# One list of 64 heads for the last attention, its maxima spread over heads 0 to 11 and its output projected between later heads

## The diff under test

The last attention becomes one list of 64 heads on each engine. The first scores of a batch are issued during head 13 of the batch before. The maxima of the next batch go one behind each of heads 0 to 11, through one PSUM bank (bank 0), since bank 1 now takes the turned output. The output is turned chunk by chunk behind heads 9 to 15 and head 0 of the next batch, and projected one head later each. The residual and the statistics of the layer norm of a batch move to head 2 of the next batch, its scaling to head 4, its transpose to head 6. In the last batch the router and the gates move up by a few heads, and only the last two chunks' projections stand behind head 63.

```diff
@@ -718,6 +718,10 @@
 
             return () if b == B - 1 else (MAX_LATE if l == 1 else MAX_DENSE).get(t, ())
 
+        def max_banks(l, b):
+
+            return 1 if l == 3 and b else 2
+
         def pe_max(pe, l, b, j):
 
             s = L[l]
@@ -725,10 +729,11 @@
             h0, n = GROUPS[g]
             if j == 0:
                 pe.wait_ge(N["xh"], turn_of(2 * l, b) + 1)
-            if j >= 2:
-                pe.wait_ge(s["mx"], b * 12 + j - 1)
+            nb = max_banks(l, b)
+            if j >= nb:
+                pe.wait_ge(s["mx"], b * 12 + j + 1 - nb)
             xq = xh[:, b, 128 * q:128 * q + 128]
-            o = bank(j % 2, n * KC)
+            o = bank(j % nb, n * KC)
             last = nc.tensor.matmul(o, xq, Mh[:, b, h0:h0 + n, :].rearrange("p h k -> p (h k)"), start=True, stop=l != 1)
             if l == 1:
                 nc.tensor.matmul(o, mpart[0][:, 128 * q:128 * q + 128], selq[b][:, h0 * KC:(h0 + n) * KC], start=False, stop=False)
@@ -743,62 +748,99 @@
             q, g = divmod(j, 3)
             h0, n = GROUPS[g]
             dve.wait_ge(s["mxp"], b * 12 + j + 1)
-            nc.vector.tensor_reduce(mx[:, q, h0:h0 + n], bank(j % 2, n * KC).rearrange("p (h k) -> p h k", h=n),
+            nc.vector.tensor_reduce(mx[:, q, h0:h0 + n], bank(j % max_banks(l, b), n * KC).rearrange("p (h k) -> p h k", h=n),
                                     AX, ALU.max).then_inc(s["mx"], 1)
 
         def ahead(m, nx):
 
             return m["b"] < B - 1
 
-        def pe_attn(pe, l, b, m, nx):
-            s = L[l]
-            pe_shift(pe, s, b)
-            pe.wait_ge(Z["nmT"], s["zb"] + b + 1)
-            pe.wait_ge(N["xl"], turn_of(2 * l, b) + 1)
-
-            def scores(h):
-                if h >= 3:
-
-                    pe.wait_ge(s["ex"], b * 16 + h - 2)
-                o = bank(2 + h % 3, S, KC)
+        def norm3(b):
+
+            return norms(6, b)[0]
+
+        def pe_attn3(pe):
+            s = L[3]
+            U3 = B * 16
+
+            def scores(u):
+                b, h = divmod(u, 16)
+                if h == 0:
+                    pe.wait_ge(Z["nmT"], s["zb"] + b + 1)
+                    pe.wait_ge(N["xl"], turn_of(6, b) + 1)
+                if u >= 3:
+                    pe.wait_ge(s["ex"], u - 2)
+                o = bank(2 + u % 3, S, KC)
                 mh, ml = Mh[:, b, h, :], Ml[:, b, h, :]
                 nc.tensor.matmul(o, mh, xh[:, b, :], start=True, stop=False)
                 nc.tensor.matmul(o, mh, xl[:, b, :], start=False, stop=False)
                 nc.tensor.matmul(o, ml, xh[:, b, :], start=False, stop=False)
                 nc.tensor.matmul(o, sel0[:, h:h + 1].to_broadcast([128, KC]), nmT[:], start=False, stop=True).then_inc(s["sT"], 1)
 
-            def values(h):
-                pe.wait_ge(s["pl"], b * 16 + h + 1)
-                d1 = DIM[l] + 1
-                vh, vl_ = vslice(l, b, h)
+            def values(u):
+                b, h = divmod(u, 16)
+                pe.wait_ge(s["pl"], u + 1)
+                if u >= 2:
+                    pe.wait_ge(s["on"], u - 1)
+                vh, vl_ = vslice(3, b, h)
                 for q in range(QT):
-                    if h >= 2 and q == 0:
-                        pe.wait_ge(s["on"], b * 16 + h - 1)
-                    o = bank(5 + h % 2, d1, off=q * d1)
-                    ph, pl = Ph[h % 3][0:KC, 128 * q:128 * q + 128], Pl[h % 3][0:KC, 128 * q:128 * q + 128]
+                    o = bank(5 + u % 2, 65, off=65 * q)
+                    ph, pl = Ph[u % 3][0:KC, 128 * q:128 * q + 128], Pl[u % 3][0:KC, 128 * q:128 * q + 128]
                     nc.tensor.matmul(o, ph, vh, start=True, stop=False)
                     nc.tensor.matmul(o, ph, vl_, start=False, stop=False)
                     last = nc.tensor.matmul(o, pl, vh, start=False, stop=True)
                 last.then_inc(s["pv"], 1)
 
-            for h in range(3):
-                scores(h)
-            for h in range(16):
-                if h < 13:
-                    scores(h + 3)
-                if ahead(m, nx):
-                    for j in MAX_STEPS.get(h, ()):
-                        pe_max(pe, l, b + 1, j)
-                values(h)
-                if h == 5 and nx:
-                    pe_norm(pe, nx)
-                if h == 10 and b == B - 1:
+            def turn(k):
+                b, c = divmod(k, 8)
+                pe.wait_ge(s["on"], 16 * b + 2 * c + 2)
+                if k >= 1:
+                    pe.wait_ge(Z["at"], s["cb"] + k)
+                for q in range(QT):
+                    last = nc.tensor.transpose(bank(1, 128, off=128 * q), attn[:, q, 128 * c:128 * c + 128], identf[:])
+                last.then_inc(Z["atp"], 1)
+
+            def project(k):
+                b, c = divmod(k, 8)
+                if c == 0:
+                    pe.wait_ge(N["xt"], turned[0])
+                    if b == B - 1:
+                        pe.wait_ge(F[3]["c"], 1)
+                pe_out_chunk(pe, s, b, c, 8, "wo3")
+
+            pe_shift(pe, s, 0)
+            for u in range(3):
+                scores(u)
+            for u in range(U3):
+                b, h = divmod(u, 16)
+                if h == 13:
+                    values(u)
+                if u + 3 < U3:
+                    scores(u + 3)
+                if h != 13:
+                    values(u)
+                if h >= 10:
+                    project(b * 8 + h - 10)
+                if h < 2 and b:
+                    project(b * 8 - 2 + h)
+                if h >= 9:
+                    turn(b * 8 + h - 9)
+                if h == 0 and b:
+                    turn(b * 8 - 1)
+                if b < B - 1 and h < 12:
+                    pe_max(pe, 3, b + 1, h)
+                if h == 3 and b == B - 1:
+                    pe.wait_ge(done, B * 6 + b)
                     pe_router(pe, 3, 0)
-            if nx:
-                pe.wait_ge(N["xt"], nx["n"] + 1)
-            if b == B - 1:
-                pe.wait_ge(F[3]["c"], 1)
-            pe_out(pe, s, b, NH[l] * DIM[l] // 128, f"wo{l}", 16)
+                if h == 6:
+                    if b == B - 1:
+                        pe.wait_ge(F[3]["c"], 1)
+                    pe_norm(pe, norm3(b))
+                if h == 12 and b < B - 1:
+                    pe_shift(pe, s, b + 1)
+            project(B * 8 - 2)
+            turn(B * 8 - 1)
+            project(B * 8 - 1)
 
         def pe_dense(pe, l):
 
@@ -1008,14 +1050,16 @@
                 act.wait_ge(s["pl"], n0 + n - 1)
             nc.scalar.activation(Pf[n % 2][0:rows, :], src, ACT.Exp, **kw).then_inc(s["ex"], 1)
 
-        def pool_attn(pool, l, b, m, nx):
-            for h in range(16):
-                pool_parts(pool, L[l], b * 16, h, KC)
-                if h == 0 and nx:
+        def pool_attn3(pool):
+            for u in range(B * 16):
+                b, h = divmod(u, 16)
+                nx = norm3(b)
+                pool_parts(pool, L[3], 0, u, KC)
+                if h == (0 if b == 0 else 4):
                     pool_rstd(pool, nx)
-                if h == 2 and nx and nx["double"]:
+                if h == 2 and nx["double"]:
                     pool_rstd(pool, nx, True)
-                if h == 10 and nx:
+                if h == 10:
                     pool_low(pool, nx)
 
         def pool_parts(pool, s, n0, n, rows):
@@ -1024,17 +1068,31 @@
             nc.gpsimd.tensor_tensor(Pl[n % 3][0:rows, :], Pf[n % 2][0:rows, :], Ph[n % 3][0:rows, :],
                                     ALU.subtract).then_inc(s["pl"], 1)
 
-        def act_attn(act, l, b, m, nx):
-            s = L[l]
-            act_shift(act, s, b)
-            for h in range(16):
-                act.wait_ge(s["sT"], b * 16 + h + 1)
-                act_exp(act, s, b * 16, h, KC, src=bank(2 + h % 3, S, KC))
-                if h == 7 and nx:
-                    act_norm(act, nx)
-                if h == 12 and b == B - 1:
+        def act_attn3(act):
+            s = L[3]
+
+            def copy_out(k):
+                act.wait_ge(Z["atp"], s["cb"] + k + 1)
+                if k >= 2:
+                    act.wait_ge(Z["op"], s["cb"] + k - 1)
+                nc.scalar.activation(aT[:, k % 2, :], bank(1), ACT.Copy).then_inc(Z["at"], 1)
+            act_shift(act, s, 0)
+            for u in range(B * 16):
+                b, h = divmod(u, 16)
+                act.wait_ge(s["sT"], u + 1)
+                act_exp(act, s, 0, u, KC, src=bank(2 + u % 3, S, KC))
+                if h >= 11:
+                    copy_out(b * 8 + h - 11)
+                if h < 3 and b:
+                    copy_out(b * 8 + h - 3)
+                if h == 8:
+                    act_norm(act, norm3(b))
+                if h == 7 and b == B - 1:
                     act_exp_logits(act, 3, 0)
-            act_out(act, s, b, NH[l] * DIM[l] // 128)
+                if h == 14 and b < B - 1:
+                    act_shift(act, s, b + 1)
```

(57 more changed lines are left out.)

## The computation

```python
def _L3_xattn_ref(x, context, ln_gamma, ln_beta, w_q, w_kv, w_out, b_out, gate):
    xn = _layernorm(x, ln_gamma, ln_beta)
    q = (xn @ w_q).reshape(B, SQ, NUM_HEADS, DIM_HEAD)
    kv = context @ w_kv
    ...
    scores = jnp.einsum('bqhd,bkhd->bhqk', q * SCALE, k)
    attn = jax.nn.softmax(scores, axis=-1)
    out = jnp.einsum('bhqk,bkhd->bqhd', attn, v).reshape(B, SQ, INNER)
    out = out @ w_out + b_out
    return out * jnp.tanh(gate[0])
...
x = x + _L3_xattn_ref(_layernorm(x, axis=-1), ctx_1024, ...)
x = x + _L3_ffn_ref(_layernorm(x, axis=-1), L3_ffn_router_w, L3_ffn_router_b, L3_ffn_expert_w)
```

## Where the time went without the edit

| | before |
|---|---|
| time, median of three | 1358.07 us |
| time of the profiled execution | 1356.85 us |
| its span in the profile | 1355.1 us |
| TensorE matmul busy | 1112.7 us (82%) |
| VectorE busy | 865.5 us (64%) |
| ScalarE busy | 743.6 us (55%) |
| GpSimd busy | 687.3 us (51%) |
| mean granted TensorE clock | 0.919 |

### One profiled run, no edit

How to read it: one execution, slowest core, us unless ns; L and a number is a source line. 1 busy time by engine, 2 the same in 40 slices (tenths; PEclk the granted TensorE clock), 3 DMA queues, 4 the chain that set the end, 5 groups by cost and what they waited for, 6 DMA issues and landing times.

```text
span 1355.1 us, 26290 instructions
## 1 busy us (share of the span) xinstructions
PE 1112.7 (82%) x10126; PEld 694.9 (51%) x10126; DVE 865.5 (64%) x2193; ACT 743.6 (55%) x1501; POOL 687.3 (51%) x688
## 2 busy tenths in 40 slices
PE   4578989989996998987899867768888878888766
PEld 2235555655654554544556534445555446656666
DVE  3667667777446974554678744558878855564498
ACT  2256656756773624344566345446776645455355
POOL 2145665655784514445477645524455545364266
PEclk9599999999997999998999988879998979899888
DMA  4000000001002100000000000010000000000000
GB/s 158 1 1 22 27 16 17 17 16 33 17 17 37 41 1 1 1 1 1 14 1 2 2 1 0 2 31 1 1 1 1 1 1 1 1 1 1 2 9 25
DMA packets 9351, 17.79 MB, mean 13 GB/s; under 512 B 5004, under 2 KB 5730, under 8 KB 8892
## 3 DMA queue, kind: packets, MB, share of 16 engines
q1 hardware_dynamic: 9228, 16.12, 4.1%
HBM read 14.52 MB, written 1.05 MB: 11 GB/s over the span
## 4 chain that ended last, share of the span: by engine, by line
PE 55%; DVE 23%; POOL 10%; ACT 6%; issue 5%; SPq 1%; DMA 0%; POOLq 0%; DVEq 0%; ACTq 0%
POOL P L1024 4%; DVE xn L267 4%; PE ps L988 3%; DVE mx L746 3%; PE ps L309 3%; PE ps L2066 3%; PE ps L2055 2%; DVE mx L1182 2%; PE ps L2056 2%; PE ps L2057 2%; POOL rstd L283 2%; PE ps L1173 2%; PE ps L1244 2%; PE ps L1247 2%; PE ps L1246 2%
## 5 line engine op out<-in xcount | busy, mean ns | idle before, releaser
L1024 POOL TENSOR_TENSOR P<-P 128x512 bf16<-128x512 f32 (+1 forms) x304 | 353.3, 1177 | 309.3 <-ACT P L1009 308.0
L1006 ACT ACTIVATE P<-ps 128x512 bf16<-128x512 f32 (+1 forms) x272 | 161.9, 595 | 96.4 <-PE ps L1247 31.7
L1009 ACT ACTIVATE P<-ps 128x512 f32<-128x512 f32 (+1 forms) x272 | 161.8, 595 | 32.6 <-POOL P L1024 32.6
L1182 DVE TENSOR_REDUCE mx<-ps 128x1 f32<-128x589 f32 x128 | 96.9, 767 | 77.5 <-PE ps L1176 75.8
L746 DVE TENSOR_REDUCE mx<-ps 128x6 f32<-128x462 f32 x144 | 80.1, 581 | 74.2 <-PE ps L732 40.4
L267 DVE TENSOR_SCALAR xn<-x,mv,rstd 128x128 f32<-128x128 f32 x128 | 75.0, 647 | 32.2 <-POOL rstd L283 32.2
L2265 POOL TENSOR_SCALAR work<-work 128x512 f32<-128x512 f32 x36 | 35.0, 971 | 97.1 <-DVE work L2223 97.1
L1932 POOL TENSOR_TENSOR work<-work 128x512 bf16<-128x512 f32 x48 | 55.7, 1161 | 44.5 <-ACT work L1905 44.3
L2303 PE MATMUL ps<-fh,xh 128*128 128x128 bf16 x256 | 50.2, 235 | 15.8 <-DVE x L2432 12.8
L1173 PE MATMUL ps<-work,xh 128*128 128x512 bf16 x128 | 52.0, 410 | 12.2 <-DVE mx L1182 11.2
L2146 ACT ACTIVATE work<-ps,cols 128x512 f32<-128x512 f32 x72 | 47.3, 688 | 22.8 <-PE ps L2057 22.5
(11 more groups left out here) (445 smaller groups left out, 3926.1 us busy)
## 6 DMA issues: line engine op xcount, KB each, us to landing
work<-in_fw SPq DMA_DIRECT2D x12, 503.0 KB, 3.4
pw<-in_pw SPq DMA_DIRECT2D x1, 2240.0 KB, 9.4
attn<-in_selB SPq DMA_DIRECT2D x4, 308.0 KB, 3.9
x<-in_x SPq DMA_DIRECT2D x1, 1024.0 KB, 4.9
attn<-in_g SPq DMA_DIRECT2D x1, 1024.0 KB
out_x<-x SPq DMA_DIRECT2D x4, 256.0 KB, 2.0
attn<-in_g SPq DMA_DIRECT2D x1, 512.0 KB
V<-in_selA SPq DMA_DIRECT2D x1, 308.0 KB, 3.0
```

Of the source, the lines that this page charges most:

```text
L1006: nc.scalar.activation(Ph[n % 3][0:rows, :], src, ACT.Exp, **kw)
L1009: nc.scalar.activation(Pf[n % 2][0:rows, :], src, ACT.Exp, **kw).then_inc(s["ex"], 1)
L1024: nc.gpsimd.tensor_tensor(Pl[n % 3][0:rows, :], Pf[n % 2][0:rows, :], Ph[n % 3][0:rows, :], ALU.subtract).then_inc(s["pl"], 1)
L1182: nc.vector.tensor_reduce(mx[:, q, h:h + 1], ps[:, p:p + 512 + KC], AX, ALU.max).then_inc(L[0]["mx"], 1)
```

## A guess before measuring

TensorE was taken to set the pace in the last attention most of the time, its work unchanged. About 4 us in each of three batches plus 10 us in the last made 22 us, so 1336 us, between 1324 and 1349 us.

## Timing with the edit

Change in run time: -1.3%.

The kernel with the change takes 1340.6 us (median, 1337.29 to 1341.47), the kernel before 1358.01 us beside it: a ratio of 0.9872 with a 95% interval of 0.9851 to 0.9894, so 1.3% faster, 17.4 us. The spans of the two profiled executions, 1355.1 and 1339.2 us, differ by 15.9 us.

A forecast was written before the change was run, and what follows sets the result against it.

The forecast's parts named there:

- TensorE's own work of 37.8 us a batch stays, so at most about 6 us of a middle batch can go, and about 4 will: Middle batches, last attention: output fills TensorE's idle time in the next heads; 43.9 us loses at most 6, about 4 net.
- Part is given back by VectorE's pile of some 20 us where TensorE has about 16, 2 to 3 us a batch: Heads 0 to 8: VectorE's reductions, residual, statistics and scaling make TensorE wait 2 to 3 us a batch.
- About 10 us in the last batch: Last batch: about 10 of 12.6 us of output go under heads in which TensorE idles 11 of 34.2 us.
- The rival, that the single bank makes TensorE and VectorE take turns at each of the 36 maxima for 30 us or more: Maxima: taking turns at 0.58 us plus as much waiting costs over 30 us, so 1368 us; slower was given 0.04.

## Review

### Why the prediction was right on the direction and the size, and wrong on the last batch

**The cause.** The change is 1.3% faster because TensorE idles less in the last attention and runs less of its work at the lower clock. From VectorE's first division to the first expert matmul (the stage) the time went from 173.1 to 157.7 us: TensorE's idle time fell from 29.6 to 18.7 us, and its busy time from 143.5 to 139.0 us for the same 1456 matmul records. The output of a batch, some 12.7 us in which only TensorE worked, now lies between heads, most of it in heads 8 to 15, and there (batch 2) TensorE is busy for 20.04 of 20.40 us at the full clock. With the output put back in one piece behind head 15 and the rest of the change kept, the whole gain went, from a ratio of 0.987 to 1.000, with 28.7 us idle and 144.8 us busy. So the change as it was built gains nothing without that interleaving.

How much of the gain is the output's own is not shown. Of the 15.8 us that the stage lost by putting it back, 6.7 us are waits for the shift of the maxima, which VectorE splits and TensorE transposes (2.2 us at head 12 of each of three batches). Neither the kernel before nor the changed one has them. In batches 1 and 2 another 3.5 us of busy time come from a stretch at the low clock right behind such a wait. Some 5.6 us are left by this estimate, 4.4 of them in the last batch. For the middle batches a rival stands: moving the maxima alone to heads 0 to 11 of the kernel before made them 2.4 and 3.0 us shorter, of the 4.1 and 3.7 us of the whole change.

**"TensorE's own work of 37.8 us a batch stays, so at most about 6 us of a middle batch can go, and about 4 will" came out in size, in part by luck.** From head 0 to the next head 0 the middle batches went from 43.9 to 39.9 and 40.2 us. But TensorE's idle time in one fell only from 6.1 to 3.7 and 3.8 us. The other 1.7 and 1.4 us are busy time, 37.8 to 36.2 and 36.4 us, because one of the two stretches at the lower clock, the one at the start of the output, went away. The prediction had taken this work as fixed, so it did not count that time. That TensorE's work sets the pace in heads 8 to 15 was shown by doing one of the four score matmuls of every head twice: this half of batch 2 grew by 1.65 us, all that was added there. The whole kernel took 13.7 us more for 13.8 added, but that nearness is made of too much and too little: heads 0 to 7 grew by 2.5 us where 1.7 were added, the last batch by 0.4 where 2.1 were.

**"Part is given back by VectorE's pile of some 20 us where TensorE has about 16, 2 to 3 us a batch" held in kind, and in size as TensorE's wait.** TensorE waits 3.3 us in batch 2 for maxima that stand behind the residual, the statistics and 3.8 us of scaling. With three quarters of the scaling left out, batches 1 to 3 became 1.3 to 1.8 us shorter each in the trace; the time, 0.9862 against 0.9872 as ratios with intervals of 0.002 to 0.0035 either way, is too coarse to show it. The pile itself was estimated too high: in heads 0 to 7 VectorE was busy for 15.06 us and TensorE for 16.36 of 19.80 us. Neither fills the stretch; they wait for each other.

**"About 10 us in the last batch" was the mis-sized term.** The last batch gained 2.6 us (42.1 to 39.5 us), the first 5.0 us (43.2 to 38.2), where 10 and 4 had been forecast. Two projections and a turn of each batch, 2.2 us, now fall behind the next batch's head 0; with these put back the last batch gained 4.8 us and the first 2.8, together 7.6. In all 22 us were forecast, and 15.4 came in the stage and 17.4 by the medians. I had let the last output vanish under heads that idle for 11 us. But a list needs later heads to cover an output, and behind the last batch there are none: its chunks are turned only from head 9 on, and the scores end at head 12. The chain of waits at the end (start us, us, what) shows what is left:

```profile
1252.41 0.61 ACT aT L1078
1253.02 0.04 issue
1253.06 1.16 PE ps L1030 x8
1254.22 0.45 PE ps L800 x4
1254.67 0.02 issue
1254.69 0.61 ACT aT L1078
1255.30 0.04 issue
1255.34 1.16 PE ps L1030 x8
1256.50 0.45 PE ps L800 x4
```

Turn, copy and projection follow each other, 2.28 us a chunk: there is one bank for the turned output and the order is project, then turn, so ScalarE's 0.61 us stands open each time. The output in one piece, through two banks, needed 1.33 us a chunk in the kernel before (0.44 us of turning and 0.89 us of projecting, with the copy behind them). The last five chunks stand in this chain from 1250.0 us to the end of the stage, some 11 us. Ahead of them VectorE's ranking for the gates (5.6 us from 1241.7 to 1247.3 us) holds up the heads. That TensorE's work does not set the pace there is shown by the doubled score matmul: 2.1 us more of it in the last batch made it 0.4 us longer. How much two banks for the last chunks, or the turn ahead of the projection, would give was not tried.

**The rival, that the single bank makes TensorE and VectorE take turns at each of the 36 maxima for 30 us or more, did not come about.** Waits for maxima come to 3.3 us in batch 2 and 6.6 us in the whole stage. (Its sum was loose, too: 36 times twice 0.58 us is 41.8 us, and 1368 us follows from 30 us only with about 20 us of gain taken off.) It is right in the small: in heads 0 to 7 the doubled score cost 2.5 us where 1.7 were added, so the two engines do take turns there.

**What was not in the sum: the place of the maxima counts by itself.** The kernel before with only the maxima moved to heads 0 to 11 was 0.24% faster (interval 0.07 to 0.42%), its middle batches 2.4 and 3.0 us shorter. But its batch 0 was 2.3 us longer, so only 3.0 us were left in the stage. Whether that share adds to the output's is not shown: with the early maxima and the output in one piece on the list nothing was left of it, but that kernel had its own 6.7 us of waits for the shift. How much of the gain the output would bring with the maxima left at heads 8 to 15 was not tried; the bank that the turned output takes was one of theirs.

### What to carry to other kernels

Where one engine works alone in a stretch that repeats for every batch, put its work under the next batch, and size the gain by that engine's idle time, not by the stretch: here 12.7 us a batch, with the maxima moved early too, became 4. Sum the whole work of the engine over a batch first, since the gain ends near that floor (37.8 of 43.9 us before, 36.2 of 39.9 us after), and ask whether part of it ran at the lower clock. When one part of a change is undone to price it, read the waits of that kernel before its time is put down to the part: here 6.7 us came from the undoing. Price the last batch on its own: with no later heads to cover it, a schedule of one bank and one chunk a head shows its bare chain at the end.

### What the runs showed of the hardware

The granted clock fell to the lower of its two levels, 1.2 of 2.4 GHz, behind stretches in which TensorE idled, and stayed there into work that was dense. In the kernel before, TensorE was busy 1.59 of 4 us from 1151.1 us and the next 4 us, busy throughout, had a clock of 0.57, with score matmuls 0.43 us apart (from 1157.24 us) that are 0.22 us apart at 1154.68 us; with the idle time ahead of the output filled, the output's first 8 us kept 1.00. "TensorE: Matmul & The Clock Gate" of the Trainium skill ("What's actually happening") says that the throttled state is the default and that recent activity releases it; the traces agree in both directions.

VectorE's subtract-and-scale of four 128 x 128 pieces took 1.10 us while GpSimd waited, and 2.2 to 4.5 us while GpSimd's subtractions of 1.15 us ran beside it, with single pieces at 1.19 us in the middle batches, about one GpSimd instruction each. The Trainium skill's "SBUF — State Buffer" ("Who interferes with whom") says that VectorE's two-port modes and GpSimd hold a shared pair of ports in turn, each for a whole instruction; the lengths here agree, and no run here changed GpSimd's side to prove it.
